# A macaron block (two expert layers around a Mamba layer): where the decay triangles are made, in which order the Mamba part starts and ends, and how the routing chains are summed and timed

## The chip, the cores and the metric

The kernel runs on one core of a Trainium2 chip. Its time is the device time of one execution in microseconds (us); of several executions the median is given. Five engines work from queues of their own: TensorE (PE, matmuls), VectorE (DVE), ScalarE (ACT), GpSimd (POOL) and SyncE (SP, which here only starts transfers). They meet through semaphores. Float32 is used throughout.

## What is computed

```python
x = x + 0.5 * ffn(layernorm(x))        # 8 experts, the best 2 of each token, softmax over the two
x = x + attn(layernorm(x))             # Mamba-2 layer and a gated MLP
x = x + 0.5 * ffn(layernorm(x))        # the same experts again

def ffn(x):    # x: 8192 tokens of 128; W1: 8 x 128 x 512, W2: 8 x 512 x 128
    scores = softmax(x @ Wg + bg); top, idx = top_k(scores, 2); p = softmax(top)
    return sum(p[i] * (relu(x @ W1[idx[i]] + b1) @ W2[idx[i]] + b2) for i in (0, 1))

def mamba2(u): # 8 sequences of 1024, 4 heads of 64, state of 128
    z, xBC, dt = split(u @ in_proj);  xBC = silu(conv4(xBC) + conv_b)
    dt = softplus(dt + dt_bias);      A = -exp(A_log)
    y = ssd(x * dt, A * dt, B, C)     # decays exp(cumsum) between the positions of a chunk
    return rmsnorm((y + D * x) * silu(z)) @ out_proj
```

## The kernel before

The 64 tiles of 128 tokens stay in SBUF as X. **The expert layers** (`f` = 0 before Mamba, `f` = 1 after it) take the tiles in three groups each, of 12, 28, 24 and 24, 24, 16 tiles; `c` numbers the groups from 0 to 5. A group is *routed*: the gate's logits, then `chain(c, part)` on VectorE, many small instructions in numbered parts, which choose two experts per token, count the tokens per expert with a prefix sum over the tiles, and give each copy a row (`pos`) in a buffer `xs` in HBM. GpSimd then scatters the normalised rows there, two indirect DMAs per tile (L450). The experts work on *pairs* of 128-row blocks, of one expert each: 16, 32, 28, 28, 28 and 20 pairs in the six groups. SP loads a pair four pairs ahead (`slots_load`, L398), TensorE turns it (L1057), multiplies it up (L1073) and down (L1098), VectorE and ScalarE apply the relu and biases, SP stores the rows in `ys`. When a group is stored, GpSimd fetches each token's two rows (L462) and VectorE adds them to X. GpSimd's order in an expert layer is fixed: scatter of the second group, fetch of the first, scatter of the third, fetch of the second, and, for f = 1, fetch of the third. A load of a group's first pair waits until its scatter has landed.

Only the first groups are routed alone. The logits of a third group ride on the pairs of the first one from pair `RIDE_AT` on, and its chain is spread over pairs: with p counted from the last riding pair, `EXP_AT`, `GAP_AT` and `COUNT_AT` say in which pair ScalarE's exponentials and TensorE's counts are made, and `chain_at` which part VectorE does; after `CHAINED` pairs it is over. The counts are two matmuls at p = `COUNT_AT` and the next one.

**The Mamba layer** goes in 16 *quads* of 4 tiles, in 20 steps k = -1 to 18, each engine with its own hand-written `step`. Step k projects and convolves quad k+1 (`ahead`), does the chunks of quad k (`now`), and the norm, MLP and residual of quads k-1, k-2, k-3 (`back1` to `back3`). For quad k+1 this chain runs through a step: TensorE `in_proj` (L1171, three blocks) and `z_proj` (L1179, four tiles; its last 4 columns are dt); ScalarE copies them (`xr` L768, `sz` L781 and L782); GpSimd makes the softplus of dt (`softplus_a`, then ScalarE's exponential L826, VectorE's reciprocal, `softplus_b` L518 to L526: a polynomial by Horner's rule); VectorE's `conv`, ScalarE's `conv_silu` (L859). Then `decay` makes SLH, the triangle TRI scaled by dt*A, 128 x 512 for each of the four tiles: the first two on ScalarE (L799, four instructions each), the last two on GpSimd (L547). TensorE multiplies each (`decay`, L1210), after all four `conv_silu` of the quad, and ScalarE takes the exponential (L806).

GpSimd also fetches the third group of the first expert layer inside Mamba's steps, four tiles a step from `FIRST` on. In the last steps group 3 is scattered and group 4 routed (`turn_xn`, `normalise`, `logits`), so that the second expert layer can start at once. `down` (L1304) is the last product of the MLP; it needs `gated(k, 3)` (L1897), the fourth product on VectorE. `seed`, `newton` and `norm_h` are small instructions on VectorE (on GpSimd before step 16) for the two root mean squares; `seed` waits for ScalarE's squares.

## Time and profile before

| what | value |
| --- | --- |
| median of 3 runs | 1477.65 us (1477.59 to 1482.38) |
| the profiled execution | 1483.44 us, its span 1481.5 us |
| mean granted TensorE clock | 0.952 of full speed |
| PE, DVE, ACT, POOL busy | 1277.6, 966.4, 878.4, 742.9 us |

The profiled execution is one of the longer ones: 5.8 us over the median. Busy times are sums over the whole span; the stages have different limits, so they are read stage by stage: 0 to 75 us routing of the first groups, 75 to 389 the first expert layer, 389 to 1120 Mamba, 1120 to 1434 the second expert layer, and then its last fetches and the output.

### The profile page before, as it was taken

The page shows a single profiled execution, that of the slowest core. Times are in us where ns is not written, and L with a number is a line of the kernel's source. Part 1 is how long each engine was busy: PE and PEld are TensorE (multiplying, and loading weights), DVE is VectorE, ACT ScalarE, POOL GpSimd, SP SyncE. Part 2 cuts the span into 40 slices and gives each one's busy share as a digit, 9 for nine tenths or more (in the row PEclk, how much of TensorE's full clock was granted, in tenths as well). Part 3 has the DMA queues.
Part 4 walks back from the last instruction along what each step waited for, and adds up shares of the span by engine and source line. Part 5 has one row for each costly group of instructions (what it writes and reads, how often), then busy time and mean ns, then how long its engine had stood idle before and what let it go on. Part 6 is the DMA issues. An engine that isn't in the chain of part 4 may idle for free. (4 is left out here: it accounts for less than half of the span.)

```text
span 1481.5 us, 32445 instructions
## 1 busy us (share of the span) xinstructions
PE 1277.6 (86%) x8731; PEld 1078.4 (73%) x8732; DVE 966.4 (65%) x3097; ACT 878.4 (59%) x2250; POOL 742.9 (50%) x1151
## 2 busy tenths in 40 slices
PE   4399999799767799999999999999788999998950
PEld 4399999799645566666666777666567999998950
DVE  7744565477466688888877778897627645555642
ACT  5256666466555667776667876667435666664620
POOL 0775627475245555535353333345760474774745
PEclk9899999899988899999999999999999999999985
DMA  9933423244100000000000000001001343442452
GB/s 343 376 105 97 111 86 120 79 119 110 44 15 15 10 10 12 15 1 1 2 1 2 1 1 2 1 11 62 34 39 50 91 121 97 124 119 85 120 155 69
DMA packets 120256, 105.77 MB, mean 71 GB/s; under 512 B 13616, under 2 KB 107824, under 8 KB 119600
## 3 DMA queue, kind: packets, MB, share of 16 engines
q1 hardware_dynamic: 103728, 70.49, 15.5%
q0 software_dynamic: 16384, 33.59, 8.0%
q8 instruction: 63, 1.03, 0.3%
q14 instruction: 81, 0.66, 0.2%
HBM read 49.50 MB, written 54.53 MB: 70 GB/s over the span
## 5 line engine op out<-in xcount | busy, mean ns | idle before, releaser
L450 POOL DMA_INDIRECT xs<-arena,pos x256 | 248.0, 969 | 193.3 <-DVE pos L1570 117.1
L462 POOL DMA_INDIRECT arena<-ys,pos x256 | 246.2, 962 | 189.8 <-DMA ys<-arena 114.0
L1098 PE MATMUL bank<-W,arena 128*128 x2432 | 300.0, 277 | 1.9 <-DVE arena L1619 1.9
L1073 PE MATMUL bank<-arena 128*128 128x128 f32 x2432 | 299.4, 277 | 2.1 <-ACT arena L680 2.1
L1073 PEld LDWEIGHTS bank<-arena 128*128 128x128 f32 x2432 | 286.4, 193 | 3.3 <-ACT arena L680 3.2
L1098 PEld LDWEIGHTS bank<-W,arena 128*128 128x128 f32 x2432 | 286.9, 194 | 2.3 <-issue 2.3
L1619 DVE TENSOR_SCALAR arena<-bank,arena 128x128 f32<-128x128 f32 x608 | 171.3, 344 | 148.8 <-PE bank L1073 95.8
L689 ACT ACTIVATE arena<-W 128x516 f32 x304 | 177.2, 641 | 64.7 <-ACT arena L695 30.4
L695 ACT ACTIVATE arena<-bank,arena 128x128 f32<-128x128 f32 x608 | 172.5, 374 | 2.5 <-PE bank L1073 2.5
L680 ACT ACTIVATE arena<-bank 128x256 f32<-128x256 f32 (+1 forms) x152 | 62.5, 411 | 183.6 <-PE bank L1057 148.4
L1639 DVE TENSOR_TENSOR arena<-bank,B 128x128 f32<-128x128 f32 x304 | 74.1, 285 | 78.2 <-PE bank L1098 73.2
L1210 PE MATMUL bank<-arena,CST 128*128 128x512 f32 x128 | 73.4, 666 | 33.4 <-ACT arena L859 33.3
L1057 PE MATMUL bank<-CST,arena 128*128 128x128 f32 x304 | 60.0, 280 | 33.7 <-DMA arena<-xs 31.3
L547 POOL TENSOR_TENSOR arena<-CST,arena 128x512 f32<-128x512 f32 x32 | 33.6, 1049 | 106.9 <-PE bank L1210 103.7
L1897 DVE TENSOR_TENSOR arena<-bank,arena 128x512 f32<-128x512 f32 x64 | 44.2, 690 | 55.0 <-PE bank L1298 53.1
L1242 PEld LDWEIGHTS bank<-arena 128*128 128x128 f32 x512 | 66.6, 197 | 15.4 <-issue 9.5
L1294 PE MATMUL bank<-arena,WMAM 128*128 128x512 f32 x128 | 70.4, 632 | 8.2 <-ACT arena L841 8.1
L1242 PE MATMUL bank<-arena 128*128 128x64 f32 x512 | 67.3, 276 | 11.0 <-DVE arena L1820 7.3
L1773 DVE SCALAR_TENSOR_TENSOR arena<-arena,SMALL 128x512 f32<-128x512 f32 x96 | 72.0, 750 | 2.6 <-ACT arena L774 0.2
L791 ACT ACTIVATE arena<-bank 128x512 f32<-128x512 f32 x64 | 38.3, 599 | 58.0 <-PE bank L1222 57.9
L1304 PE MATMUL bank<-WMAM,arena 128*128 128x128 f32 x512 | 62.3, 282 | 9.1 <-DVE arena L1897 9.1
L1298 PE MATMUL bank<-arena,WMAM 128*128 128x512 f32 x128 | 67.2, 607 | 2.1 <-DVE arena L1897 2.1
(270 smaller groups left out, 2379.1 us busy)
## 6 DMA issues: line engine op xcount, KB each, us to landing
arena<-xs SPq DMA_DIRECT2D x152, 128.0 KB
ys<-arena SPq DMA_DIRECT2D x152, 128.0 KB
xs<-arena SPq DMA_DIRECT2D x2, 3584.0 KB, 39.1
W<-w2p SPq DMA_DIRECT2D x2, 2048.0 KB, 12.1
xs<-arena SPq DMA_DIRECT2D x1, 4096.0 KB, 29.0
xs<-arena,pos POOLq DMA_INDIRECT x256, 2.3
arena<-ys,pos POOLq DMA_INDIRECT x256, 2.6
out<-X SPq DMA_DIRECT2D x6, 512.0 KB, 6.3
```

The lines of the kernel that those rows point to most:

```text
L450: pool.indirect_dma_start(out=xs[c], out_offset=bass.IndirectOffsetOnAxis(ap=pos[g][:, w, t:t + 1], axis=0), in_=xn_tile(c, t), in_offset= ...
L462: pool.indirect_dma_start(out=rows[:, w, :], out_offset=None, in_=ys[c], in_offset=bass.IndirectOffsetOnAxis(ap=pos[c % GROUPS][:, w, t:t ...
L689: act.activation(w1c[2 * r + a], W1[:, ds(e[a], 1), :], ACT.Copy).then_inc(w1_ready, 1)
L695: last = act.activation(Hh[par][:, h, 0:P], psHid[par][0][:, h * P:(h + 1) * P], ACT.Relu, bias=w1c[2 * r][:, HID + h:HID + h + 1])
L1073: last = pe.matmul(psHid[par][a][:, h * P:(h + 1) * P], w1c[2 * r + a][:, h * P:(h + 1) * P], xT[par][:, a * P:(a + 1) * P], start=True, s ...
L1098: last = pe.matmul(psOut[par][:, a * P:(a + 1) * P], Hh[par][:, h, a * P:(a + 1) * P], W2[:, ds(e[a], 1), h, :], start=(h == 0), stop=(h = ...
L1210: pe.matmul(R[:, :], LOW, SLH[i % 2].rearrange("p h l -> p (h l)"), start=True, stop=True).then_inc(m_r, 1)
L1242: last = pe.matmul(psY[:, h * HD:(h + 1) * HD], MT[i % 2][:, h, :], XD[i % 2][:, h * HD:(h + 1) * HD], start=False, stop=(h == HEADS - 1))
L1294: pe.matmul(psA[:, :], wm("gate")[:, b * P:(b + 1) * P], HT, start=True, stop=True).then_inc(m_ga, 1)
L1619: last = dve.tensor_scalar(Hh[par][:, h, P:2 * P], psHid[par][1][:, h * P:(h + 1) * P], w1c[2 * r + 1][:, HID + h:HID + h + 1], 0.0, ALU.a ...
L1639: last = dve.tensor_tensor(Yb[r][:, a:a + 1, :], psOut[r % 2][:, a * P:(a + 1) * P].unsqueeze(1), B2[:, ds(e[a], 1), :], ALU.add)
L1773: link(dve.scalar_tensor_tensor(CV[:, c, :], XR[u][:, b, t:t + 512], w[:, t:t + 1], CV[:, c, :], ALU.mult, ALU.add))
```

## The change

It has these parts.

- **Triangles.** GpSimd's `decay` makes all four; ScalarE's is gone, and so is GpSimd's wait for ScalarE's part.
- **Softplus.** `softplus_b` goes in pairs: its 18 dependent instructions become 13, two of them 64 wide and two 32 wide, with scratch and constants in W2's space. SP's second load of W2 therefore waits for the last `m_da`.
- **z first.** For quads 0, 1 and 2 `z_proj` and `sz` stand ahead of `in_proj` and `xr`.
- **Fetches.** `FIRST` goes from -1 to 0: each fetch of the third group is made one step later.
- **Chains.** Prefix sums by a scan instruction instead of shifted adds; the parts 6 to 13 are now 6 to 10, `COUNT_AT` 10 becomes 8, a chain takes 14 pairs instead of 20, and the riding pairs of the second layer begin at 7 instead of 10. Inside Mamba (group 3, step 13) the parts 7 and 8 stand together ahead of the first convolution, and 9 where 10 was.
- **Drain.** From step 16 on `gated(k-3, 3)` stands ahead of `seed` on VectorE and `down(k-3)` ahead of `turn_xn(4, ...)` on TensorE; ScalarE's `normalise(4, 0)` and `(4, 1)` go from the end of step 15 to behind the squares of step 16.

```diff
-        FIRST = -1
-        RIDE_AT = (1, 10)
+        FIRST = 0
+        RIDE_AT = (1, 7)
+        Z_FIRST = (0, 1, 2)
-        EXP_AT, GAP_AT, COUNT_AT = 3, 10, 10
+        EXP_AT, GAP_AT, COUNT_AT = 2, 8, 8
+        CHAINED = COUNT_AT + 6
...
+                            sp.wait_ge(m_da, QUADS)
                             sp.dma_start(W2[:, :, :, :], w2p).then_inc(s_w1, DMAS)
...
-                own.link(pool.tensor_scalar(PO, S2, 2.0 / 15, 2.0 / 13, ALU.mult, ALU.add))
-                for d in (11, 9, 7, 5, 3, 1):
-                    own.link(pool.tensor_tensor(PO, PO, S2, ALU.mult))
-                    own.link(pool.tensor_scalar(PO, PO, 1.0, 2.0 / d, ALU.mult, ALU.add))
+                own.link(pool.tensor_tensor(four, rep(S2, 4), bc(CO[0], 16), ALU.mult))
+                own.mark(pool.tensor_tensor(S2, S2, S2, ALU.mult))
+                own.link(pool.tensor_tensor(four, four, bc(CO[1], 16), ALU.add))
+                pair = PA.rearrange("p (a q b) -> p a q b", a=2, q=2)
+                own.link(pool.tensor_tensor(two, pair[:, :, 1, :], rep(S2, 2), ALU.mult))
+                own.mark(pool.tensor_tensor(PC, S2, S2, ALU.mult))
+                own.link(pool.tensor_tensor(two, two, pair[:, :, 0, :], ALU.add))
+                own.link(pool.tensor_tensor(PO, two[:, 1, :], PC, ALU.mult))
+                own.link(pool.tensor_tensor(PO, PO, two[:, 0, :], ALU.add))
...
                 if ahead:
                     softplus_b(k + 1, v)
+                    decay(k + 1, v, 0)
+                    decay(k + 1, v, 1)
                     decay(k + 1, v, 2)
...
-                if ahead:
-                    decay(n, v, 0)
-                    decay(n, v, 1)
                     conv_silu(n, v, 2)
...
+                    own.mark(dve.tensor_copy(sums, counts))
+                    link(dve.memset(turned[1], 1.0))
+                    link(dve.memset(ahead[:, 0:1, :], 0.0))
+                    link(dve.tensor_tensor_scan(turned[0], turned[1], turned[0], 0.0, ALU.mult, ALU.add))
...
-                if p in (4, 5, 6, 7):
-                    chain(d, p - 3)
-                if p == 11:
+                if p in (3, 4, 5, 6):
+                    chain(d, p - 2)
+                if p == COUNT_AT + 1:
                     chain(d, 5)
                     chain(d, 6)
-                if 12 <= p <= 18:
-                    chain(d, p - 5)
+                if COUNT_AT + 2 <= p < CHAINED:
+                    chain(d, p - COUNT_AT + 5)
...
+                late = k >= QUADS
+                if late and back3:
+                    gated(k - 3, 3)
                 if back1 or back2:
                     seed(k)
```

Three places show the moves, as lists of instructions in the order of each engine.

GpSimd before, at Mamba's step -1: 64 fetches (56 of the second group and the first 8 of the third), `softplus_a` (four rows), `softplus_b` up to its end, then the third and, from step 0, the fourth triangle (L547).

```order
L462 DMA arena<-ys,pos 128x128 x64
L509 TENSOR_TENSOR arena<-arena,SMALL 128x16
...
L518 TENSOR_TENSOR arena<-arena 128x16
L519 TENSOR_TENSOR arena<-arena 128x16
L520 TENSOR_SCALAR arena<-arena 128x16
L522 TENSOR_TENSOR arena<-arena 128x16
L523 TENSOR_SCALAR arena<-arena 128x16
...
L526 TENSOR_TENSOR arena<-arena,ANEG 128x16
L547 TENSOR_TENSOR arena<-CST,arena 128x512 x2
L462 DMA arena<-ys,pos 128x128 x8
```

GpSimd in the changed kernel, at the same place (W is W2's space, L638 sets a constant).

```order
L466 DMA arena<-ys,pos 128x128 x56
L638 MEMSET W 128x1
...
L523 TENSOR_TENSOR arena<-arena 128x16
L526 TENSOR_TENSOR W<-arena,W 128x64
L527 TENSOR_TENSOR arena<-arena 128x16
L528 TENSOR_TENSOR W<-W 128x64
L530 TENSOR_TENSOR W<-W,arena 128x32
L531 TENSOR_TENSOR W<-arena 128x16
L532 TENSOR_TENSOR W<-W 128x32
...
L537 TENSOR_TENSOR arena<-arena,ANEG 128x16
L557 TENSOR_TENSOR arena<-CST,arena 128x512 x4
L466 DMA arena<-ys,pos 128x128 x8
```

The eight fetches have moved behind the triangles, the polynomial is shorter, and four triangles stand where two stood.

ScalarE before, in step -1: the copies of `in_proj` (L768) stand ahead of those of `z_proj` (L781, L782), the triangles (L799) ahead of the last two `conv_silu`.

```order
L759 ACTIVATE arena<-bank,SMALL 128x512
L768 ACTIVATE arena<-bank 128x512 x3
L781 ACTIVATE arena<-bank 128x4
L782 ACT_TABLE_LOAD
...
L826 ACT_TABLE_LOAD
L826 ACTIVATE arena<-arena 128x16
...
L799 ACTIVATE arena<-CST,arena 128x128 x8
L859 ACTIVATE arena<-arena,SMALL 128x512
L859 ACTIVATE arena<-bank,SMALL 128x512
```

ScalarE in the changed kernel (L797 and L798 are `sz`, L784 is `xr`, L833 the softplus exponential, L866 `conv_silu`).

```order
L775 ACTIVATE arena<-bank,SMALL 128x512
L797 ACTIVATE arena<-bank 128x4
L798 ACT_TABLE_LOAD
...
L784 ACTIVATE arena<-bank 128x512 x3
L833 ACT_TABLE_LOAD
L833 ACTIVATE arena<-arena 128x16
...
L866 ACTIVATE arena<-arena,SMALL 128x512 x3
L866 ACTIVATE arena<-bank,SMALL 128x512
```

The z copies have passed the three `xr`, which now stand directly ahead of the exponential, and the eight triangle instructions are gone.

TensorE before, from the end of step 15 to step 16: `up_b` (L1298), the turns of group 4 (L1011), then `down` (L1304) and the logits (L1027).

```order
L1273 MATMUL bank<-WMAM,arena 128x128 x2
L1298 MATMUL bank<-arena,WMAM 128x512
L1011 MATMUL bank<-CST,arena 128x128 x8
L1304 MATMUL bank<-WMAM,arena 128x128 x16
L1027 MATMUL bank<-SMALL,arena 128x8 x4
```

TensorE in the changed kernel (L1318 is `down`, L1020 the turns, L1036 the logits).

```order
L1287 MATMUL bank<-WMAM,arena 128x128 x2
L1312 MATMUL bank<-arena,WMAM 128x512
L1318 MATMUL bank<-WMAM,arena 128x128 x16
L1020 MATMUL bank<-CST,arena 128x128 x8
L1036 MATMUL bank<-SMALL,arena 128x8 x4
```

`down` now stands ahead of the turns.

## Rows read from the trace of the kernel before

**Rows 1.** The page: busy time of PE, and a costliest group (busy, mean ns, idle before).

```profile
PE 1277.6 (86%) x8731; PEld 1078.4 (73%) x8732; DVE 966.4 (65%) x3097; ACT 878.4 (59%) x2250; POOL 742.9 (50%) x1151
...
L547 POOL TENSOR_TENSOR arena<-CST,arena 128x512 f32<-128x512 f32 x32 | 33.6, 1049 | 106.9 <-PE bank L1210 103.7
```

**Rows 2.** Busy time by stage; last columns: granted clock, DMA share, GB/s.

```profile
74.80:388.80 314.00, 302.77 (x2660) 300.61 (x2660) 179.92 (x695) 190.46 (x528) 169.06 (x177) 0.98 0.36 100
388.80:424.40 35.60, 17.14 (x35) 7.22 (x36) 17.59 (x57) 17.65 (x34) 18.14 (x33) 0.76 0.08 20
424.40:462.80 38.40, 29.10 (x141) 20.08 (x139) 26.92 (x72) 23.21 (x53) 17.29 (x33) 0.91 0.06 15
...
666.30:706.90 40.60, 37.51 (x197) 26.15 (x196) 31.68 (x84) 27.25 (x67) 20.14 (x51) 1.00 0.00 1
...
950.90:995.30 44.40, 41.07 (x199) 28.61 (x198) 39.29 (x112) 27.17 (x65) 15.80 (x38) 0.92 0.01 2
```

**Rows 3.** PE in order of time, first expert layer, into the third group.

```profile
259.01 0.38 PE L1057 MATMUL bank<-CST,arena 128*128 128x128 f32 x2
...
262.81 0.38 PE L1057 MATMUL bank<-CST,arena 128*128 128x128 f32 x2
...
275.48 0.69 PE L1057 MATMUL bank<-CST,arena 128*128 128x128 f32 x2 [8.72 <-DMA arena<-xs]
...
281.59 0.38 PE L1057 MATMUL bank<-CST,arena 128*128 128x128 f32 x2
```

**Rows 4.** POOL by line, 205 to 276 us.

```profile
L450 POOL DMA_INDIRECT xs<-arena,pos x48 | 46.5, 969 | 42.2 <-DVE pos L1570 27.8 <-issue 14.3
```

**Rows 5.** Second expert layer: POOL by line, 1236 to 1345 us.

```profile
L462 POOL DMA_INDIRECT arena<-ys,pos x48 | 45.7, 951 | 31.7 <-DMA ys<-arena 17.4 <-issue 14.3
L450 POOL DMA_INDIRECT xs<-arena,pos x32 | 31.0, 970 | 9.8 <-issue 9.8
```

**Rows 6.** Second expert layer: PE in order of time, at the third group.

```profile
1346.71 0.69 PE L1057 MATMUL bank<-CST,arena 128*128 128x128 f32 x2 [6.58 <-DMA arena<-xs]
```

**Rows 7.** Mamba's step -1 in order of time.

```profile
402.20 0.22 POOL L509 TENSOR_TENSOR arena<-arena,SMALL 128x16 f32<-128x16 f32 x1
...
404.67 0.22 POOL L518 TENSOR_TENSOR arena<-arena 128x16 f32<-128x16 f32 x1 [0.92 <-DVE arena L1785]
...
413.90 0.22 POOL L526 TENSOR_TENSOR arena<-arena,ANEG 128x16 f32<-128x16 f32 x1 [0.18 <-POOL arena L525]
...
414.15 2.65 ACT L799 ACTIVATE arena<-CST,arena 128x128 f32<-128x128 f32 x8 [6.29 <-POOL arena L526]
...
418.13 6.42 PE L1210 MATMUL bank<-arena,CST 128*128 128x512 f32 x8 [13.54 <-ACT arena L859]
```

**Rows 8.** What PE waited for in steps 0 and 1 (us, times, longest).

```profile
PE bank L1210 <- ACT arena L859: 10.5, 2, 5.5
```

**Rows 9.** ScalarE's table load ahead of a z gate, Mamba, by line.

```profile
L782 ACT ACT_TABLE_LOAD x16 | 20.5, 1283 | 0.1
```

**Rows 10.** What PE waited for in steps 2 to 14.

```profile
PE bank L1210 <- ACT arena L859: 9.3, 9, 1.5
```

**Rows 11.** Step 6, POOL and DVE side by side, in order of time.

```profile
685.03 1.27 POOL L560 TENSOR_TENSOR arena<-X,arena 128x512 f32<-128x512 f32 x1
...
685.35 0.98 DVE L1784 TENSOR_SCALAR arena<-arena 128x16 f32<-128x16 f32 x1 [0.36 <-ACT arena L826]
```

**Rows 12.** Drain, PE, ACT and the last scatter of POOL, in order of time.

```profile
1065.06 3.17 ACT L637 ACTIVATE arena<-X,nb,rs 128x128 f32<-128x128 f32 x8
...
1074.37 6.03 PE L1304 MATMUL bank<-WMAM,arena 128*128 128x128 f32 x32 [5.42 <-DVE arena L1897]
...
1097.92 3.84 PE L1304 MATMUL bank<-WMAM,arena 128*128 128x128 f32 x32 [2.79 <-DVE arena L1897]
...
1107.82 0.96 POOL L450 DMA_INDIRECT xs<-arena,pos  x1 [0.30 <-issue]
```

**Rows 13.** DVE by line, 0 to 35 us: the shifted adds of the first chain.

```profile
L1544 DVE TENSOR_TENSOR arena<-arena 128x88 f32<-128x88 f32 (+3 forms) x4 | 0.9, 220 | 0.0
```

More of the change, by code:

```diff
@@ L623, in _ @@
                     pool.wait_ge(m_set, 1)
+                    pool.wait_ge(rows_ready, PAIR0[GROUPS])
+                    for i in range(4):
+                        own.mark(pool.memset(CO[0][:, i:i + 1], 2.0 / (4 * i + 3)))
+                        own.mark(pool.memset(CO[1][:, i:i + 1], 2.0 / (4 * i + 1)))
                     for k in range(-1, QUADS + 2):
@@ L791, in xt_ @@
                 act.activation(XT[i % 2], psX[:, :], ACT.Copy).then_inc(m_xt, 1)
-            def decay(k, u, i):
-                act.wait_ge(m_da, k + 1)
-                wait(act, m_r, QT * k + i - 1)
-                wait(act, m_sl, QT * k + i)
-                for h in range(HEADS):
-                    last = act.activation(SLH[i % 2][:, h, :], TRI, ACT.Copy, scale=DA[u][:, 4 * i + h:4 * i + h + 1])
-                last.then_inc(m_sl, 1)
             def exp_r(k, i):
@@ L889, in step @@
                     xt_(k, 1)
+                if n in Z_FIRST:
+                    for i in range(QT):
+                        sz(n, v, i)
                 if ahead:
@@ L909, in step @@
                     xr(n, v, 2)
+                if ahead and n not in Z_FIRST:
                     sz(n, v, 0)
@@ L913, in step @@
                     xt_(k, 2)
-                if ahead:
+                if ahead and n not in Z_FIRST:
                     sz(n, v, 2)
                     sz(n, v, 3)
+                if ahead:
                     exp_a(n)
@@ L1331, in step @@
                     chunk_y(k, u, 0)
+                if n in Z_FIRST:
+                    for i in range(QT):
+                        z_proj(n, v, i)
                 if ahead:
@@ L1347, in step @@
                     skip_term(k, u, 1)
-                if ahead:
+                if ahead and n not in Z_FIRST:
                     z_proj(n, v, 0)
@@ L1352, in step @@
                     chunk_y(k, u, 1)
-                if ahead:
+                if ahead and n not in Z_FIRST:
                     z_proj(n, v, 2)
@@ L1949, in step @@
                     norm_h(k - 2, u)
-                if back3:
+                if back3 and not late:
                     gated(k - 3, 3)
@@ L1991, in step @@
                     chain(3, 7)
+                    chain(3, 8)
                 if ahead:
@@ L2002, in step @@
                     weigh_w(k, u, 2)
-                if second:
-                    chain(3, 8)
                 if ahead:
@@ L2010, in step @@
                     chain(3, 3)
-                if second:
-                    chain(3, 9)
                 if ahead:
@@ L2036, in step @@
                     norms(BEGIN[1], SIZE[1])
-                if second:
-                    chain(3, 12)
                 if back2:
```

77 lines of the change are left out of this document (33 added, 44 removed).

## The prediction, made before the changed kernel ran

> **What bounds the kernel now.** I read the page first: TensorE is busy for 1277.6 of 1481.5 us [rows 1], so time can only come from its pauses, from its work at the low clock, or from the ends. The busy times by stage say where: the first expert layer at a clock of 0.98, Mamba's step -1 (17.14 of 35.6 us busy, 0.76), steps 0 to 2 near 0.9, a steady step (6) with 37.51 of 40.6 us busy at 1.00, step 13 with 44.4 us at 0.92 [rows 2]. Then I took the waits of TensorE stage by stage, and for each the row that ended it.
>
> **First expert layer: the third group comes late.** Pairs follow each other in 262.81 - 259.01 = 3.80 us. The third group's first pair should start at 266.6, but starts at 275.48, since its load waited for the scatter, and the next follows after 6.11 instead of 3.80 [rows 3]: 8.9 of pause and 2.3 of work at the low clock, 11.2 us. The scatter is 48 transfers, 46.5 + 14.3 = 60.8 us, and ahead of it GpSimd sat idle for 27.8 us until the chain gave `pos` [rows 4]. The change gives `pos` at p = 12 instead of 17: 5 x 3.80 = 19 us earlier, less than those 27.8, so GpSimd is free by then. 19 us are more than the 8.9 missing. **Saved: 11.2** (bounds 8.9 and 11.2). What can be late next is only TensorE's count, which now waits for `chosen` two pairs behind it and not three: I charge 0.5 over all three spread chains (0 to 1.5).
>
> **Second expert layer: the same pause stays.** It is 6.58 us at 1346.71 [rows 6]. There GpSimd is not waiting for a chain: 48 fetches (45.7 + 14.3 = 60 us) start when the first group is stored, and the 32 scatters (31.0 + 9.8) follow without a pause [rows 5]. An earlier chain does nothing for it. The two counting matmuls of the last chain now run before the first group is stored instead of after it, so the fetches, and with them the end, come later: **+0.8**, by my estimate from a pair or two of 0.2 to 0.6 us more than 3.80 (0 to 1).
>
> **The start.** Of the first chain four shifted adds go (0.9 in sum [rows 13]) with the copies between them, and later three more small ones; two memsets and two scans come in. A scan is nowhere in the trace: between one add of 0.2 and the four that it replaces. The first scatter starts 0 to 1.5 us earlier, and its landing is among the large fills: **saved 0.7** (0 to 1.5).
>
> **Mamba's step -1.** TensorE stands for 13.54 us until `conv_silu`, which stands behind the triangles of ScalarE, which wait for GpSimd's softplus [rows 7]. *z first*: `softplus_a` starts at 402.20 now. With z_proj ahead, four copies and the table load of 1.28 [rows 9] follow the first transform, so it starts about 4.5 earlier; but the exponential stands on ScalarE behind the three `xr`, which come 4 us later. The exponential does not move: I count nothing for it (0 to 1). *Softplus*: 404.67 to 414.12 is 9.45 us for 18 instructions, 0.525 each with the semaphore [rows 7]; 13 of them, with two links fewer and the wide ones somewhat dearer, 6.2 (5 to 7). Saved 3.2. *Triangle*: the first is ready 1.05 [rows 1] after the softplus instead of 2.65 for two, and `conv_silu` no longer stands behind them (about 1.3, two instructions of 0.7): saved 2.9. TensorE starts at 412.0 instead of 418.1. **Saved 6.1** (4 to 8). The fetches that leave this step cost nothing in step 0, whose triangles were held up by TensorE (103.7 us of GpSimd's idle time ahead of L547 [rows 1]).
>
> **Steps 0 and 1.** TensorE pauses for 10.5 us at the same place [rows 8], and the same terms seem to be there. But z first now costs: `in_proj` waits for all four `sz`, some 4.3 us (two z products, table load 1.28, four silus of 0.5) of which the moved z work gives back 2.2; the three `conv` on VectorE, which has no pause in the rest of these steps, come 3.5 to 4.4 us later, and `conv_silu` follows them. By my working the fourth `conv_silu` ends near 454.5 to 456 where TensorE started at 455.6, and the same in step 1. **Saved 1.0 over both** (-4 to 8).
>
> **Steady steps.** In steps 2 to 14 the pause is 9.3 us in nine pieces of at most 1.5 [rows 10]. `conv_silu` 2 and 3 come up to 2.65 earlier; GpSimd has about 3 us less softplus and 2.1 more triangle, so it is no later. The cover is thin, though: a VectorE instruction of 0.17 us took 0.98, until GpSimd's 1.27 us product beside it ended [rows 11]. Two more products of 1.05 in each step fall next to `conv`, and can push `conv_silu` to where TensorE arrives. I take **7.5 saved** (0 to 9.3).
> The Trainium skill, SBUF — State Buffer, section "SBUF: two separate sides", says that the port pair which VectorE and GpSimd share is an exclusive lock, also against a VectorE instruction with two SBUF inputs. By that rule each added triangle stops VectorE for up to its whole length, as in rows 11; the rival on the other side below is what it would make here.
>
> **Step 13.** Ahead of the point where TensorE waited for VectorE stand, of the chain, parts 5, 6 and half of 7, some 11 short instructions; now it is 18, about 2 us more. Later there are fewer. The step already dips to a clock of 0.92 [rows 2], so the low clock is not new. **Costs 1.5** (-3 to 3).
>
> **Drain.** `down(13)` waited 5.42 us for `gated`, which stood behind `seed`, which stood behind ScalarE's squares and the 3.17 us of `normalise`; `down(14)` waited 2.79 [rows 12]. Now `down(13)` starts about 5.5 earlier, but turns, `copy_xn` and the second normalise come behind it: 4.7 left there, and 1.1 more at `down(14)`. GpSimd's last scatter starts at 1107.82 [rows 12], TensorE takes the second layer up at 1120; of these 12 us about 3.5 are needed to land and load, and the scatter moves with `norm_h` too, so it stays hidden. **Saved 5.8** (3 to 8).
>
> **The sum**: -11.2 + 0.5 + 0.8 - 0.7 - 6.1 - 1.0 - 7.5 + 1.5 - 5.8 = -29.5. The profiled execution of 1483.4 (span 1481.5) becomes 1453.9. It was 5.8 over the median; the terms are pauses that every execution has, so 1477.65 - 29.5 = 1448.
>
> **Rivals.**
> *The port eats Mamba's gain.* GpSimd's products delay VectorE, and softplus in wide instructions is no shorter (64 wide beside `conv` at 0.6 or more). For it: rows 11, and `conv` stands just there. Against: VectorE is busy for only 31.7 of 40.6 us in a steady step [rows 2]. Then steps -1 to 13 give nothing in sum, and 11.2 + 0.7 + 5.8 - 1.3 = 16.4 are left: 1461. Chance 0.20.
> *The clock comes on top.* After the pauses of 5 us in steps 0 and 1 TensorE works at the low clock, which is why these steps run at about 0.9 [rows 2]. If the pauses fall to 2 us in two pieces and the clock stays up, about 3 us per step and the 9.3 of [rows 10] in full come back: 1448 - 10 = 1438. Chance 0.17.
> *The pause in the first expert layer only moves*, for instance since GpSimd's fetches or the count hold it: 1448 + 11 = 1459. Against it are the 27.8 idle us. Chance 0.04.
> *Slower.* Every added triangle holds VectorE for its full 1.05 us on TensorE's path: 2 x 1.05 x 16 = 33.6, and Mamba's own gains are gone: 1477.65 - 16.4 + 33.6 = 1495. It decides from 0.5 us per triangle on (16.4 / 32). Chance 0.03.
> *Nothing shows*, since the saved pauses come back as others of the same length: 1477. Chance 0.02.
>
> **How the numbers follow.** My forecast, 1448 (own range 1441 to 1455), has 0.54. To hold 8 in 10 the range takes in half of the clock's case and most of the port's: 1436 to 1462. A measurement of this kernel tells about 0.5%, 7.4 us, from no change. Faster by more than that are the forecast, the clock, the port and the moved pause: 0.95, of which I keep 0.94; within 0.5%: 0.03; slower: 0.03.
>
> **What would show it.** The third group's first pair of the first layer 3.80 us behind the one before it, and 6 to 7 us of pause still in the second layer. TensorE's first triangle product of step -1 about 6 us sooner after that step's start, with a pause of 7 to 8 instead of 13.5, and released by GpSimd, not ScalarE. In steps 0 and 1 a pause still of 1 to 3 us there, and a new one at `in_proj`. In steady steps no pause at the triangle product; if there is one behind `conv_silu`, the port rival is right. Step 13 of 45 to 46 us. `down(13)` right behind `gated(13, 3)`. I am wrong altogether if GpSimd's products stretch VectorE's `conv` in every step.

## The result, and the profile after

The changed kernel takes 1467.9 us (median of 10 runs, 1464.5 to 1476.1) against 1479.3 for the one before: a ratio of 0.992 (0.990 to 0.994), 11 us faster, where 29.5 were forecast. The forecast of 1448 and its range to 1462 are missed. Each experiment was timed beside runs of its own of the kernel before; "us against before" is its ratio less 1, times 1480. Of all executions one is left out as a slow one: of the kernel `mixed` below, one of six took 3345.6 us at a granted clock of 1.00, and what held it is not known.

First the page's busy times, and three groups of its part 5 (busy, mean ns of one, idle before):

```profile
PE 1273.3 (87%) x8731; PEld 1071.5 (73%) x8732; DVE 983.1 (67%) x3023; ACT 842.1 (58%) x2122; POOL 759.6 (52%) x1111
...
L557 POOL TENSOR_TENSOR arena<-CST,arena 128x512 f32<-128x512 f32 x64 | 76.9, 1212 | 81.3 <-PE bank L1224 76.8
L1224 PE MATMUL bank<-arena,CST 128*128 128x512 f32 x128 | 68.5, 623 | 17.3 <-POOL arena L557 7.7
...
L1779 DVE SCALAR_TENSOR_TENSOR arena<-arena,SMALL 128x512 f32<-128x512 f32 x96 | 78.9, 822 | 2.5 <-ACT arena L790 0.2
```

Two things are to be seen against [rows 1]. The triangles (L557, L547 before) are 64 instead of 32, and each is longer, 1212 instead of 1049 ns. VectorE has 74 instructions less but is busy 16.7 us more.

The stages (start and end, length, then busy time and instructions of TensorE, its weight loads, VectorE, ScalarE and GpSimd; the granted clock is the third column from the end): the pairs of the first expert layer, step -1, steps 0 and 1, step 13.

```profile
74.57:378.50 303.93, 300.46 (x2660) 298.44 (x2660) 178.64 (x683) 190.88 (x528) 167.60 (x176) 1.00 0.37 103
378.50:410.80 32.30, 19.44 (x34) 8.52 (x35) 17.50 (x45) 15.28 (x26) 11.71 (x30) 0.68 0.02 4
410.80:447.10 36.30, 27.06 (x140) 18.35 (x138) 26.92 (x66) 19.91 (x42) 17.93 (x29) 1.00 0.06 16
447.10:489.80 42.70, 32.68 (x146) 21.53 (x146) 30.88 (x80) 22.45 (x52) 22.61 (x41) 0.88 0.05 13
...
938.80:983.00 44.20, 39.20 (x199) 28.09 (x198) 37.71 (x99) 24.92 (x57) 17.17 (x35) 0.96 0.01 3
```

I set both traces side by side at marks that TensorE passes in both (its first transpose of step -1, the first matrix product of each step's sums, the first pair of the second layer):

| stage | before | after | change | forecast |
| --- | --- | --- | --- | --- |
| start and first expert layer, to 391.70 / 381.14 | | | -10.6 | -11.4 |
| step -1 | 32.7 | 29.7 | -3.0 | -6.1 |
| steps 0 and 1 | 79.1 | 79.1 | 0 | -1.0 |
| steps 2 to 14 | 531.1 | 531.4 | +0.2 | -6.0 |
| drain, to the first pair of the second layer | 85.6 | 78.8 | -6.8 | -5.8 |
| second expert layer and end | 361.3 | 362.6 | +1.3 | +0.8 |
| sum, the span of the profiled execution | 1481.5 | 1462.6 | -18.9 | -29.5 |

Both executions are 1.9 us longer than their spans (1483.4 and 1464.5). So half of what was forecast for Mamba is missing in the profiles alone, and the medians lie 7.5 us nearer to each other than the two profiles do.

**The first layer's third group** does not wait any more; the pairs follow at 3.79 us (compare [rows 3]):

```profile
260.14 0.38 PE L1066 MATMUL bank<-CST,arena 128*128 128x128 f32 x2
263.93 0.38 PE L1066 MATMUL bank<-CST,arena 128*128 128x128 f32 x2
267.72 0.38 PE L1066 MATMUL bank<-CST,arena 128*128 128x128 f32 x2
```

The pair that holds the count is longer, since TensorE waits for VectorE's `chosen` (L1547):

```profile
162.95 0.38 PE L1066 MATMUL bank<-CST,arena 128*128 128x128 f32 x2
167.18 0.56 PE L1098 MATMUL bank<-arena,CST 128*128 128x192 f32 x2 [0.27 <-DVE arena L1547]
168.73 0.43 PE L1066 MATMUL bank<-CST,arena 128*128 128x128 f32 x2 [0.99 <-issue]
```

The pair takes 168.73 - 162.95 = 5.78 us instead of 3.79.

**Step -1**, in order of time. Beside [rows 7], counted from TensorE's first transpose (381.14 here, 391.70 there):

```profile
388.30 5.14 PE L1183 MATMUL bank<-arena,WMAM 128*128 128x512 f32 x6 [0.63 <-ACT arena L798]
...
393.48 0.60 ACT L784 ACTIVATE arena<-bank 128x512 f32<-128x512 f32 x1 [0.79 <-PE bank L1183]
394.10 1.28 ACT L833 ACT_TABLE_LOAD   x1
395.39 0.22 ACT L833 ACTIVATE arena<-arena 128x16 f32<-128x16 f32 x1
...
396.28 0.22 POOL L522 TENSOR_TENSOR arena<-arena 128x16 f32<-128x16 f32 x1 [6.32 <-DVE arena L1791]
...
403.07 0.27 POOL L537 TENSOR_TENSOR arena<-arena,ANEG 128x16 f32<-128x16 f32 x1 [0.18 <-POOL arena L536]
403.51 2.04 POOL L557 TENSOR_TENSOR arena<-CST,arena 128x512 f32<-128x512 f32 x2 [0.18 <-POOL arena L537]
...
404.61 1.22 PE L1224 MATMUL bank<-arena,CST 128*128 128x512 f32 x1 [7.73 <-POOL arena L557]
```

`in_proj` (L1183) starts at 7.16 instead of 1.41, behind z; the exponential (L833) stands behind the last `xr` (L784); so `softplus_b` (L522) starts at 396.28 - 381.14 = 15.1 us, and before at 404.67 - 391.70 = 13.0. It is 2.2 **later**. The softplus then takes 7.06 instead of 9.45, and from its end to TensorE's product it is 1.27 instead of 4.01. Together -3.0.

**A steady step** (3, with fetches), GpSimd and VectorE side by side:

```profile
561.22 2.18 DVE L1779 SCALAR_TENSOR_TENSOR arena<-arena,SMALL 128x512 f32<-128x512 f32 x2
561.29 3.01 POOL L557 TENSOR_TENSOR arena<-CST,arena 128x512 f32<-128x512 f32 x2 [0.27 <-POOL arena L537]
563.44 1.41 DVE L1781 SCALAR_TENSOR_TENSOR arena<-arena,SMALL 128x512 f32<-128x512 f32 x1
...
568.01 0.69 DVE L1903 TENSOR_TENSOR arena<-bank,arena 128x512 f32<-128x512 f32 x1
568.26 1.04 POOL L557 TENSOR_TENSOR arena<-CST,arena 128x512 f32<-128x512 f32 x1 [3.96 <-PE bank L1224]
568.62 2.83 DVE L1754 TENSOR_SCALAR arena<-X,mean,rs 128x128 f32<-128x128 f32 x6
```

Two triangles stand beside `conv` (L1779 and L1781), whose instructions take 1.41 us and more instead of 0.75; 19 of its 144 instructions in the run do so, where none did before. The layer norm (L1754, 0.34 each alone) is hit by the other two. `gated` (L1903), which reads PSUM, takes its 0.69 undisturbed beside a triangle, and none of its 64 takes more in the whole run.

What TensorE waited for, steps 2 to 14 (us in all, times, longest):

```profile
PE bank L1269 <- DVE arena L1817: 6.5, 6, 3.6
PE bank L1224 <- ACT arena L813: 6.2, 4, 1.8
```

The nine pauses behind `conv_silu` of [rows 10], 9.3 us, are gone; four of 6.2 us at the same product stand in steps 2 to 5, behind ScalarE's first exponential `exp_r` (L813).

The +0.2 us of steps 2 to 14 is a sum of gains and losses. Steps 7, 8 and 14 are 1.5, 1.8 and 1.1 us shorter; steps 2 to 6 and 12 are 2.1, 0.8, 0.9, 1.7, 0.3 and 0.8 us longer. GpSimd's fetches and VectorE's adds of the fetched rows stand in steps 0 to 5 (before: -1 to 4), so step 5 also has the work that was in step -1. Step 10 is 1.9 us shorter, but only since the profile of before has 41.9 us there, where every other step 9 to 11 of the two has 40.0 to 40.5.

### The profile page after: what moved, and what is told of

It reads as the page before. It is cut to its first block and busy times, and to the rows that moved or that the text cites. A ratio compares the mean times of both kernels' runs of the same rounds, so it can differ in the third digit from the quotient of the medians.

```text
span 1462.6 us, 32205 instructions
## 1 busy us (share of the span) xinstructions
PE 1273.3 (87%) x8731; PEld 1071.5 (73%) x8732; DVE 983.1 (67%) x3023; ACT 842.1 (58%) x2122; POOL 759.6 (52%) x1111
## 5 line engine op out<-in xcount | busy, mean ns | idle before, releaser
L557 POOL TENSOR_TENSOR arena<-CST,arena 128x512 f32<-128x512 f32 x64 | 76.9, 1212 | 81.3 <-PE bank L1224 76.8
L1224 PE MATMUL bank<-arena,CST 128*128 128x512 f32 x128 | 68.5, 623 | 17.3 <-POOL arena L557 7.7
L1779 DVE SCALAR_TENSOR_TENSOR arena<-arena,SMALL 128x512 f32<-128x512 f32 x96 | 78.9, 822 | 2.5 <-ACT arena L790 0.2
L848 ACT ACTIVATE arena<-bank 128x512 f32<-128x512 f32 x64 | 38.2, 597 | 62.6 <-PE bank L1308 51.7
L807 ACT ACTIVATE arena<-bank 128x512 f32<-128x512 f32 x64 | 38.3, 599 | 58.9 <-PE bank L1236 58.3
L1903 DVE TENSOR_TENSOR arena<-bank,arena 128x512 f32<-128x512 f32 x64 | 44.0, 688 | 39.3 <-PE bank L1312 37.7
```

The source lines that it names most:

```text
L557: pool.tensor_tensor(SLH[i % 2], rep(TRI, HEADS), bc(DA[u][:, 4 * i:4 * i + 4], P), ALU.mult).then_inc(m_sl, 1)
L1779: link(dve.scalar_tensor_tensor(CV[:, c, :], XR[u][:, b, t:t + 512], w[:, t:t + 1], CV[:, c, :], ALU.mult, ALU.add))
```

## Experiments

All of these are edits of the changed kernel, unless it says "the kernel before". All results, with the 95% interval of the ratio to the kernel before and the time worked out from the ratio:

| kernel | ratio | interval | us against before |
| --- | --- | --- | --- |
| the change (first timing; again) | 0.9922; 0.9925 | 0.9904 to 0.9940; 0.9909 to 0.9940 | -11.5; -11.1 |
| chains_only (kernel before) | 0.9928 | 0.9911 to 0.9945 | -10.7 |
| soft_only (kernel before) | 0.9911 | 0.9892 to 0.9929 | -13.2 |
| drain_only (kernel before) | 0.9986 | 0.9972 to 1.0000 | -2.1 |
| z_only (kernel before) | 1.0077 | 1.0052 to 1.0103 | +11.4 |
| scalar_tri | 0.9915 | 0.9899 to 0.9931 | -12.6 |
| z_old; z_old2 | 0.9875; 0.9845 | 0.9856 to 0.9894; 0.9819 to 0.9872 | -18.5; -22.9 |
| no_z_no_tri | 0.9843 | 0.9822 to 0.9863 | -23.2 |
| held | 0.9951 | 0.9935 to 0.9967 | -7.3 |
| horner | 0.9927 | 0.9908 to 0.9945 | -10.8 |
| horner_scalar | 0.9999 | 0.9986 to 1.0013 | 0 |
| adds_late | 0.9935 | 0.9907 to 0.9962 | -9.6 |
| count9 | 0.9916 | 0.9894 to 0.9938 | -12.4 |
| mixed | 0.9827 | 0.9807 to 0.9848 | -25.6 |
| best1 | 0.9800 | 0.9776 to 0.9824 | -29.6 |
| best2; best_fetch | 0.9808; 0.9798 | 0.9785 to 0.9832; 0.9777 to 0.9819 | -28.4; -29.9 |

z_old and z_old2 are one program, timed on two chips, and lie 4.4 us apart. A difference of that size between kernels that were not timed together shows nothing by itself.

### The same kernel again

> The changed kernel once more, for a second profile. The change's profiled execution (1464.5) was the shortest of its ten and that of before (1483.4) one of the longest, so the 19 us between the two profiles are more than the 11.4 between the medians. If the difference between executions lies in single places (a DMA that lands later, a stretch at the low clock), the two profiles of the same program show where: I expect a median of 1466 to 1470, Mamba's steps equal within 0.3 us, and the rest of the spread in the expert layers.

1469.2 us, profile 1469.2. Steps 3 to 14 are equal to the first profile within 0.4 us. Steps 0 and 1 took 37.6 and 44.8 us instead of 36.3 and 42.8, with the same pauses and more of TensorE's work at the low clock (0.95 and 0.81 instead of 1.00 and 0.88):

```profile
412.00:449.60 37.60, 28.58 (x139) 19.11 (x137) 26.89 (x66) 19.91 (x42) 18.07 (x28) 0.95 0.06 15
449.60:494.40 44.80, 35.20 (x147) 23.69 (x147) 31.21 (x80) 22.45 (x52) 21.78 (x41) 0.81 0.05 12
```

The spread was expected in the expert layers and is not there (296.8 and 296.1 us for the first one's pairs). It sits where TensorE has pauses. The largest case is the drain, which took 84.2 us in the profile of z_old and 78.1 in that of z_old2, the same program (from the sums of quad 15 to the end of the last `down`). Ten microseconds at the same place in z_old and in the change:

```profile
1054.70:1064.70 10.00, 9.31 (x37) 7.49 (x37) 1.12 (x4) 3.61 (x9) 7.99 (x9) 0.57 0.12 48
```

```profile
1061.20:1071.20 10.00, 8.43 (x44) 5.17 (x43) 1.82 (x5) 7.13 (x18) 7.98 (x9) 1.00 0.12 48
```

### The triangles: ScalarE again

```diff
-                    decay(k + 1, v, 0)  # GpSimd
-                    decay(k + 1, v, 1)
...
+                    decay(n, v, 0)      # ScalarE, ahead of conv_silu(n, v, 2)
+                    decay(n, v, 1)
```

> The changed kernel with ScalarE making the first two triangles again, as before. Port theory: VectorE's conv takes 0.75 us everywhere instead of 1.41 in 19 of 90; the step -1 is 2.7 us longer (triangles and conv_silu behind each other on ScalarE), steps 7, 8 and 14 together about 4.3 longer (pause at the triangle product as before), but steps 2 to 6 about 5.5 shorter and step 12 0.8; in sum +0.5 us against the change (-1 to +3). Forecast's theory (the triangles bring 7.5 in the steady steps, and what is missing was lost elsewhere): +10 us.

1468.4 us, 0.8 less than the change on the same chip: the port theory's number. Steps 3 and 4 of the change, and of this kernel:

```profile
534.30:575.60 41.30, 37.87 (x199) 26.50 (x198) 36.31 (x88) 24.77 (x57) 24.33 (x44) 1.00 0.05 14
575.60:616.60 41.00, 37.37 (x197) 26.12 (x196) 35.30 (x85) 24.95 (x59) 24.02 (x43) 1.00 0.05 14
```

```profile
535.20:574.90 39.70, 37.93 (x200) 26.62 (x199) 34.65 (x88) 27.09 (x65) 21.64 (x42) 1.00 0.06 14
574.90:614.30 39.40, 37.42 (x197) 26.22 (x196) 33.67 (x85) 27.29 (x67) 21.34 (x42) 1.00 0.05 15
```

The same instructions on TensorE and VectorE (x197, x85); VectorE is busy 1.6 us less, and the step is 1.6 us shorter. Not one `conv` is stretched. One thing was not foreseen: with ScalarE's triangles back, the pause at the triangle product was only 0.34 us, against up to 1.5 in the kernel before (steps 3 to 8):

```profile
PE bank L1234 <- ACT arena L874: 2.0, 6, 0.3
```

That pointed at the softplus.

### The triangles held back, and the adds moved

```diff
                     softplus_b(k + 1, v)
+                    hold(m_cvd, NX * (k + 2))
```

> The changed kernel with one more wait: GpSimd's first triangle of a quad waits until VectorE's three conv of that quad are done, so the products don't stand beside them. The triangles are made 3.5 us later in a steady step, still about when TensorE takes the first. Port theory: conv back to 0.75 us, the 1.3 us by which VectorE is late in steps 2 to 5 goes and with it the pause of 1.5 at the triangle product: -3 to -7 us. If the port is hit just as often by the products beside VectorE's next work (adds of the fetched rows, norm): within 1 us. If the triangles now come too late for TensorE: +1 to +10 us.

1473.3 us, 4 more. In the profile the loss is in steps 0 and 1, 86.4 us together where the two profiles of the change have 79.1 and 82.4: there TensorE now waits 0.9 us in each for GpSimd's triangle, and 3.0 instead of 1.4 us ahead of each next step for VectorE, so the triangles come too late, the third theory. Steps 2 to 14 take 530.6 us instead of 531.4, the second theory: no `conv` is stretched now, but what stands beside the triangles instead is. The four adds of fetched rows, 0.34 us each alone, take 2.70 instead of 1.12:

```profile
611.89 2.70 DVE L1654 SCALAR_TENSOR_TENSOR X<-arena,wtop,X 128x128 f32<-128x128 f32 x4
612.35 2.10 POOL L557 TENSOR_TENSOR arena<-CST,arena 128x512 f32<-128x512 f32 x2 [2.88 <-DVE arena L1782]
```

```diff
-                    add_last(2, k - FIRST)         # adds_late: from here ...
                 if back2:
                     gated(k - 2, 1)
+                    add_last(2, k - FIRST)         # ... to here
```

> The changed kernel with VectorE's adds of the fetched rows (12 short instructions, 3.2 us with the statistics) behind gated(k-2, 1) instead of ahead of it. In steps 2 to 5 TensorE stands 1.5 us at the triangle product for ScalarE's first exponential, which stands behind a gate, which waits for VectorE's gated, which stands behind those adds and the stretched conv. If this chain is the cause, the pause goes and steps 2 to 5 fall from 41.1-41.4 to 39.5-40, in sum 4 to 7 us less than the change. If the lateness only moves on to the next piece of VectorE (the layer norm, which TensorE needs at the step's start): within 1 us or slower.

The pauses at the triangle product did go, and steps 2 to 5 stayed at 44.4, 41.3, 41.1 and 41.4 us. TensorE now stands at `up_b`, for the next `gated`:

```profile
616.87 1.12 PE L1312 MATMUL bank<-arena,WMAM 128*128 128x512 f32 x2 [2.26 <-DVE arena L1903]
```

So my chain through `exp_r` is refuted as the cause; it was only the place where VectorE's lateness came out. In the second half of such a step VectorE has no wait left. Its last one in step 4 of the change is at 594.03, for 0.46 us, and in the 22 us behind it it is busy for 21.23:

```profile
594.03 1.02 DVE L1790 TENSOR_SCALAR arena<-arena 128x16 f32<-128x16 f32 x1 [0.46 <-ACT arena L833]
```

```profile
594.60:616.60 22.00, 18.56 (x75) 10.61 (x74) 21.23 (x50) 14.77 (x35) 10.29 (x18) 1.00 0.00 1
```

The same half of step 4 before the change, and with ScalarE's triangles (scalar_tri), has the same 50 instructions of VectorE:

```profile
604.60:626.60 22.00, 19.10 (x81) 11.49 (x79) 19.60 (x50) 17.76 (x44) 10.35 (x22) 1.00 0.01 2
593.60:614.30 20.70, 18.90 (x77) 10.99 (x76) 19.86 (x50) 17.37 (x43) 7.91 (x17) 1.00 0.00 1
```

With the stretched ones they take 21.23 us instead of 19.60 or 19.86, and against scalar_tri the step is about as much longer (1.6 us). Before the change VectorE had 2.4 us to spare in this half, and TensorE stood for `conv_silu` instead.

### The softplus

```diff
-                own.link(pool.tensor_tensor(four, rep(S2, 4), bc(CO[0], 16), ALU.mult))
...
-                own.link(pool.tensor_tensor(PO, PO, two[:, 0, :], ALU.add))
+                own.link(pool.tensor_scalar(PO, S2, 2.0 / 15, 2.0 / 13, ALU.mult, ALU.add))
+                for d in (11, 9, 7, 5, 3, 1):
+                    own.link(pool.tensor_tensor(PO, PO, S2, ALU.mult))
+                    own.link(pool.tensor_scalar(PO, PO, 1.0, 2.0 / d, ALU.mult, ALU.add))
```

> The changed kernel with the old softplus (Horner's rule, 18 dependent instructions), all triangles still on GpSimd. From the runs so far: softplus_b is 2.4 us longer, which in step -1 lies on the path: +2.4. In the steady steps GpSimd makes the first triangle several us before TensorE takes it, so the softplus costs nothing there: +2 to +3.5 us against the change. Rival (the shorter softplus is what TensorE gains in every step): +2.4 plus 0.8 to 1.2 in each of 9 steps, +10 us.

> The changed kernel with both undone: the old softplus and the first two triangles on ScalarE. With the triangles alone undone the pause at the triangle product in steps 2 to 8, 13 and 14 was 0.34 us, where it was 0.8 to 1.5 before the change; ScalarE's triangles stand ahead of conv_silu and wait for the softplus. If the shorter softplus made that difference, then here the pause is 1.5 again and the time is that of the run with ScalarE's triangles plus 2.4 (step -1) plus about 1.1 in each of 9 steps: +10 to +13 us against it. If something else in the change did it: only +2.4.

The Horner form instead of the pairs: 1472.0 (its interval overlaps that of the change), so with GpSimd's triangles the shorter softplus is worth 0 to 3 us, in step -1. With ScalarE's triangles it is worth 12.3: 1480.7 against 1468.4, with pauses of 0.8 to 1.5 back in steps 3 to 8:

```profile
PE bank L1227 <- ACT arena L867: 7.8, 6, 1.5
```

The two runs part the theories cleanly. ScalarE's triangles are made right ahead of `conv_silu`, wait for the softplus and hold `conv_silu` back. GpSimd's hold nothing back there: in step 3 the first is ready 4.2 us before TensorE takes it, and with Horner's rule still 0.9 us. In steps 0 and 1, though, TensorE waits 2.4 us for it with Horner's rule, where it waited 1.6 for `conv_silu`.

soft_only is the first of these edits the other way round: the pairs put into the kernel before, and nothing else.

> The kernel before with the softplus in pairs alone (triangles as before on ScalarE and GpSimd). If the pause at the triangle product was set by the softplus ahead of ScalarE's triangles, the step -1 gets 2.4 shorter, steps 0 and 1 2.4 each, and the pauses of 0.8 to 1.5 in steps 2 to 8, 13 and 14 fall to 0.34: 9 to 14 us less than before, more than the whole change gave in Mamba. If the triangles' place is what matters: -2.4 to -4.

13.2 us faster than before, more than the whole change. Step -1 is 30.4 us, steps 0 and 1 are 34.7 and 38.6 (38.4 and 40.7 before), and the nine pauses of [rows 10], 9.3 us, are nine of 3.9:

```profile
PE bank L1224 <- ACT arena L873: 3.9, 9, 1.2
```

### z first

```diff
-        Z_FIRST = (0, 1, 2)
+        Z_FIRST = ()
```

> The changed kernel with z behind in_proj in the first three quads too (the z part undone alone). Theory z: in step -1 in_proj starts 5.7 us later than before and xr with it, ScalarE's exponential stands behind them and softplus_b starts 2.2 us later; without it softplus_b starts about 12.3 us after the step's start instead of 15.1: 2.9 us saved in step -1, and 1 to 4 us more in steps 0 and 1, whose pause at in_proj goes: -3 to -6 us against the change. Rival (the port alone made steps -1 to 1 miss their forecast): within 1 us of the change.

1464.3, 4.9 less than the change; step -1 27.1 instead of 29.7 us, steps 0 and 1 74.2 instead of 79.1. By itself, in the kernel before:

> The kernel before with z first for quads 0, 1 and 2 alone. With the triangles and the softplus undone in the changed kernel the time was that of before, although the chains alone gave 10.4 and the drain about 2: so what was left, z first and the shift of the fetches, must cost about 12. If it is z first: +8 to +12 us against before, in steps -1 (+1.6), 0 (+5) and 1 (+2), where in_proj waits for ScalarE's four silu and xr and the softplus come later. If it is the fetches: 0 to +3 here (undoing z alone in the changed kernel gave back 4.9).

It costs 11.4 us. Its steps 0 and 1 take 44.2 and 45.0 us, at 0.81 and 0.85 of the clock:

```profile
428.00:472.20 44.20, 33.11 (x139) 22.12 (x138) 26.55 (x72) 23.36 (x53) 17.25 (x33) 0.81 0.05 13
472.20:517.20 45.00, 33.63 (x148) 22.90 (x147) 28.05 (x75) 24.14 (x58) 20.52 (x44) 0.85 0.05 12
```

The pauses at the triangle product are as long as before (5.5 and 5.0, [rows 8]), and `in_proj` waits come on top: everything from `xr` on is late by the same amount.

### The parts that are not Mamba's steps

Both are the kernel before with one part of the diff: the chains (scans, part numbers, `COUNT_AT`, `RIDE_AT`), or the order in the drain.

> The kernel before with the new chains alone (scans, 14 pairs, riding pairs from 7 in the second layer). From the profiles: the third group's stall goes (-11), the count's pair costs 2.0 instead of 1.0 (+1.0), the start -0.3, the second layer +1.1: -9 us against before (-8 to -11). If the stall came back elsewhere: within 3 us of before. Mamba's steps as before, except step 13 by a few tenths up to 2 us.

-10.7 us; the first layer's pairs take 295.9 us instead of 306.3, the second layer's last pair starts 2.2 later than before, counted from its start. In its one profile Mamba's steps 0 to 14 are 4.3 us shorter, nearly all of it in steps 10 and 13, where the granted clock was lower before, and the drain is 2.6 us longer.

> The kernel before with the new order of the drain alone (the fourth gated ahead of seed, down ahead of turn_xn, normalise(4, 0) and (4, 1) behind the squares of step 16). The two profiles give 84.9 and 78.1 us from the sums of quad 15 to its finish: -6.8 us (-5 to -8). If the second layer's first scatter then comes late: -2 to -4.

-2.1 us (0 to -4.1): not what two profiles had given. The pauses at `down` are as in the change, 0.85 us each where the first two were 5.42 and 2.79 [rows 12], but its drain has ten microseconds at half the clock and took 82.6 us:

```profile
1069.20:1079.20 10.00, 10.00 (x33) 7.04 (x31) 1.82 (x5) 3.41 (x7) 8.03 (x8) 0.50 0.12 46
```

Over all profiles here the old order took 84.9 to 87.5 us (4 profiles, mean 85.5), the new one 78.0 to 84.2 (16 profiles, ten of them under 79, mean 79.9). These means are of different kernels, but they stand 5.6 us apart, near the 5.8 of the forecast.

```diff
-        EXP_AT, GAP_AT, COUNT_AT = 2, 8, 8
+        EXP_AT, GAP_AT, COUNT_AT = 2, 8, 9
```

> The changed kernel with TensorE's count one pair later (COUNT_AT 9 instead of 8, the chain 15 pairs). In the change the count's pair takes 5.78 us in the first expert layer and 6.02 in the second instead of 3.79, since TensorE stands for VectorE's `chosen`, which is two pairs behind it. If that wait is what it costs, both pairs fall to 4.0 to 4.5 and the third group's stall stays away (the scatter has 10 us in hand): -2.5 to -3.5 us. Rival (the pair is long because the counts themselves are in it, wherever they stand): the pairs stay at 5.5 or more and the time within 0.5 us.

Nothing that can be measured. In the first layer the count's pair takes 4.82 instead of 5.78 us and all pairs 295.2 instead of 296.1. In the second the count's pair is down from 6.02 to 4.42, but the pair of the third group's pause is up from 10.58 to 11.91: there GpSimd's fetches and scatters are on the path, and they start only 0.3 us earlier.

### Do the parts add up, and what beats both

```diff
-        Z_FIRST = (0, 1, 2)
+        Z_FIRST = ()
+        ON_SCALAR = (1, 2, 3, 4, 5, 6, 7, 13)      # mixed: quads whose first two triangles ScalarE makes
...
-        RIDE_AT = (1, 7)
+        RIDE_AT = (1, 11)                          # best1, and COUNT_AT 9
```

> A version meant to beat both: z behind in_proj in all quads, the short softplus, the drain and the chains of the change; the first two triangles on ScalarE for quads 1 to 7 and 13 (steps 0 to 6 and 12, where GpSimd has fetches or VectorE is nearly full), on GpSimd for the others. By the port theory its steps 3 to 6 take 39.6 us instead of 41.1 and step 12 40.6 instead of 41.4, step -1 stays at 27 and steps 7, 8 and 14 stay 0.6 below those with ScalarE: 5 to 6 us under the run with z undone alone (1464.3), about 1459. If the effects don't add: 1462 to 1465.

1454.7 us (median of its five other executions), by its ratio 25.6 less than before. Steps 3 to 6 take 39.4 to 39.9 us, steps 7 and 8 38.6 and 38.8, as expected.

> The mixed version with two numbers of the chains changed: the count one pair later (9), and the riding pairs of the second layer from pair 11 instead of 7, so that the counts stand behind the first group's last pairs and not ahead of them. The first layer's pairs take 295.2 instead of 296.7 us; in the second the fetches start 122 to 123 us after the layer's start instead of 125 and with them the third group 2.4 us earlier, of which about half was given back in the pair behind it: -1.5 - 1.2 = -2.7 us against mixed, about 1454. If the fetch's start isn't set by the riding pairs: -1 at most.

**1448.3 us**, 29.6 less than before, the fastest kernel here together with the next two. The fetches of the second layer start 122.1 us after the layer does, instead of 125.1. The pairs of its second layer take 2.9 us less than those of mixed, those of its first 1.2. By the ratios it gained 4.0 where 2.7 were expected, but the two intervals overlap; in the profile its steps 0 to 2 were 2.3 us shorter as well, with the same code.

best_fetch sets `FIRST` back to -1; best2 moves `chain(3, 8)` of step 13 behind `weigh_w(k, u, 2)`.

> The best version so far with the fetches in steps -1 to 5 again instead of 0 to 6 (the part of the change not yet taken apart). Step 6 has no fetches then (-0.5 to -1 us), step -1 has them ahead of softplus_a, which then waits for the last of them about 0.5 us longer than for ScalarE, and the adds, and step 0 starts with GpSimd free: within 2 us of best1, sign open. If the shift was worth something for step -1 as it was meant: +2 to +4.

> The best version so far with part 8 of the chain in step 13 where it was before the change, behind the second piece of conv's neighbours instead of ahead of the first conv. In step 13 TensorE stands 3.6 us for VectorE at the out product where it stood 1.9 before, and a stretch at a granted clock of 0.66 follows: step 13 goes from 45.7 to 42.5-44.5 us, -1 to -3 us against best1. If VectorE is so full there that it makes no difference where the part stands: 0.

Both are at the ratio of best1: neither the shift of the fetches nor the place of the chain's part 8 is worth anything that intervals of 2 us to either side, or a little more, can show, although step 13 itself went from 45.7 to 43.2 us in the profile. What one profile shows at a place with a low clock is not yet a gain.

The edits of z_old and scalar_tri together, and z_old once more:

> The changed kernel with z first and the triangles both undone: chains, softplus, drain and the fetch shift stay. If the parts add up from the single runs (chains -10.4, softplus -12.9, drain -2.1 against before), it stands at about -25, 1456 us, and the triangles on GpSimd cost the changed kernel 7 to 9 us once z first is gone, although undoing them with z first in place gave only 0.8. If the parts don't add: 1461 to 1465, as with z alone undone.

> The changed kernel with z alone undone, again, so that the two stand on one chip: 1464 us (1462 to 1466).

1461.5 and 1459.8 us, side by side: with z first gone, it makes no difference in sum who makes the triangles. My expectation of 7 to 9 us was wrong; it added up ratios from different chips. The profiles show why the sum is nothing: GpSimd's triangles save 3 us in step -1 (27.0 against 30.0) and 0.6 in each of steps 7, 8 and 14, and cost 3 in steps 0 and 1 and 1.7 to 1.8 in each of steps 3 to 5. The mixed version takes them only where they pay.

## Why the prediction was wrong, by its steps

**What held.** The first layer's pause is gone, and nothing took its place (-10.6 with count and start, for -11.4); the count cost 1.0 where 0.5 was charged, the start gave 0.3 instead of 0.7. The second layer kept its pause and lost 1.3 (0.8 forecast), through the fetches, as the text said. A scan took 357 ns (128x96), within its bounds. GpSimd released the first product of step -1 after 7.73 us, and the triangle's term there was 2.7 for 2.9.

**Step -1: "the exponential does not move: I count nothing for it".** This failed. It moved 2.2 us later. I had put `xr` 4 us late, and `in_proj` was 5.75, because the z products wait for ScalarE's copies and table load (1.08 us) and `in_proj` for all four (0.63). Undoing z alone gave the 2.6 us back in the profile. The softplus took 7.06 instead of 6.2.

**Steps 0 and 1: "saved 1.0 over both".** The mark came out at 0 (3.3 longer in the second profile), inside the stated bounds, but the terms were mis-sized: in the kernel before, the softplus alone gives 5.8 us there (soft_only) and z first alone takes 10.1 (z_only); in the change z first takes 5 to 8 (z_old). I had priced z's part at 4.3 less 2.2. That the mark is near the forecast is luck, as large terms cancelled, and the single runs do not add up to it: -5.8 and +10.1 leave 4.3 that the other parts gave back, not taken apart.

**Steady steps: "7.5 saved".** This failed, and is the largest miss: +0.4 (steps 2 to 14 less step 13). Of the 9.3 us of pause I had left 1.8 for what the added triangles do to VectorE. It is 1.4 to 1.6 us in each such step, and in steps 3 to 5 it lies on TensorE's path. The rival of the port had this mechanism, and its evidence had been in [rows 11]; I set it aside with VectorE's 31.7 of 40.6 us. That share is a mean over a step without fetches. In the second half of a step with them VectorE is busy 19.60 of 22.0 us before the change and 21.23 of 22.0 with it, for the same 50 instructions. In two points that rival was wrong too: the softplus in wide instructions is shorter (7.06 for 9.45), and the sign that I gave for it, a pause behind `conv_silu`, did not come, since the lateness came out behind `exp_r`. Its own time was 1461; measured were 1467.9. The Trainium skill, SBUF — State Buffer, section "SBUF: two separate sides", makes the pair of ports an exclusive lock between GpSimd and a VectorE instruction with two SBUF inputs. The trace agrees for `conv` (0.75 to 1.41), the adds (four from 1.12 to 2.70 beside two products) and for `gated`, which has one of its inputs in PSUM and kept 0.69. The layer norm's scaling, with one wide input in SBUF, was lengthened too (0.34 to 1.17 at most). The slower rival, the full 1.05 us of each triangle on TensorE's path, is refuted: it gave 1495, a triangle lengthens what stands beside it by 0.66 to 0.86 us, and in steps 7, 8 and 14 none of that reaches TensorE.

**What the gain was put down to.** This failed as well. The forecast credited the relief of the steady steps to the triangles' place. The experiments give it to the softplus: with ScalarE's triangles kept it is worth 12 to 13 us, with GpSimd's 0 to 3. Either edit removes the same pause, so the second one could only add its cost.

**Step 13: "+1.5".** The pause grew as said, 3.62 where before it was 1.9, but the step took 44.2 instead of 44.4 us, not 45 to 46. With the same pause of 3.6 it took 44.2 to 46.2 us in the other profiles, at granted clocks of 0.96 to 0.93; before, the 1.9 went with 0.92.

**Drain: "saved 5.8".** The pauses went as said. In the two profiles it gave 6.8, by itself 2.1 (0 to 4.1) in the median, and over all profiles 5.6. How much of it the clock takes back on average stays open.

**The base.** "The terms are pauses that every execution has, so 1477.65 - 29.5". The two profiles stand 18.9 apart and the medians 11.4. The profile of before (1483.4) is near the longest of ten runs (1477.6 to 1483.6), that of the change the shortest of ten. The same program's profiles differ by up to 6 us in one stage, through the low clock.

The single parts, each timed against before, sum to -10.7 - 13.2 - 2.1 + 11.4 = -14.6, and the whole gives -11.5. The 3 us between, triangles and overlaps of the parts, is about the size of the intervals and stays open.

## What to carry to other kernels

Read an engine's slack in the half of a step where the extra load will fall, not in the mean of the step; and before a load goes to an engine that shares a path with another, look at what will stand beside it there: beside `gated`, which reads PSUM, it cost nothing, beside `conv`, the adds and the layer norm's scaling, from SBUF to SBUF, most of its length. When two edits attack the same wait, price each with the other in place; the cheaper one alone (a softplus with fewer dependent links) may be worth the whole. A reordering that puts a late input first moves everything behind it: follow the old first one to its last user.

## What the runs showed that was not expected

A GpSimd product of 1.04 us lengthens a VectorE instruction from SBUF to SBUF beside it mostly by 0.66 to 0.86 us and is itself lengthened up to 1.57. The layer norm's statistics (L1469), which read SBUF too but have one input alone, kept 0.27 to 0.30 in all 192. The spread between executions of one program is TensorE's low clock, at the same places with the same pauses: steps 0 and 1 (0.88 or 0.81 granted in step 1) and the drain (78.1 or 84.2 us for one program).
